# Splitting the load of the first weight matrix into eight, and turning the loop over the first eight Q tiles inside out

**Trace summary.** One profiled execution on the slowest core, in us unless ns is written; L12 is line 12 of the kernel. 1 busy time (PEld: TensorE's weight loads), 2 busy tenths in 40 slices (PEclk: granted clock), 3 DMA queues, 4 the chain that ended last, 5 costly groups with the idle time before them and its releaser, 6 DMA issues.

```text
span 427.3 us, 4388 instructions; the slowest of 8 cores (423.6 to 427.3 us)
## 1 busy us (share of the span) xinstructions
PE 341.3 (80%) x1488; PEld 148.6 (35%) x1488; DVE 186.5 (44%) x353; ACT 108.8 (25%) x159; POOL 12.1 (3%) x20
## 2 busy tenths in 40 slices
PE   0049999999999999999999958699999465668620
PEld 0014444444444444444354524244444121122100
DVE  0003444444444444333665535643321756785571
ACT  0000000000000000001223313637351547297972
POOL 5000000050000000000000000000000000000000
PEclk9999999999999999999999989899999756666665
DMA  7999950079000000004990000002443266013338
GB/s 82 162 166 165 154 90 0 2 91 153 3 0 2 0 2 0 0 2 115 318 352 4 0 1 2 1 0 100 98 132 66 99 148 147 2 50 147 145 136 310
DMA packets 33430, 36.80 MB, mean 86 GB/s; under 512 B 19712, under 2 KB 23936, under 8 KB 33408
## 3 DMA queue, kind: packets, MB, share of 16 engines
q0 software_dynamic: 9792, 11.28, 19.0%
q1 hardware_dynamic: 23616, 25.24, 18.9%
HBM read 31.02 MB, written 12.58 MB: 102 GB/s over the span
## 4 chain that ended last, share of the span: by engine, by line
PE 61%; DVE 12%; ACT 10%; DMA 8%; issue 7%; DVEq 0%; POOL 0%; ACTq 0%; SPq 0%; POOLq 0%
PE ps L286 39%; PE ps L386 13%; DMA wb<-wq 6%; DVE negmax_s L407 5%; ACT probsT L360 5%; PE ps L559 2%; PE ps L347 2%; ACT a_roll L491 2%; DMA af<-abf 2%; PE ps L535 1%; PE ps L573 1%; ACT HT L682 1%; DVE ps L401 1%; DVE stream L622 1%; PE ps L547 1%
## 5 line engine op out<-in xcount | busy, mean ns | idle before, releaser
L286 PE MATMUL ps<-xf,wb 128*128 128x512 bf16 x512 | 113.1, 385 | 27.7 <-DMA wb<-wq 27.7
L286 PEld LDWEIGHTS ps<-xf,wb 128*128 128x128 bf16 x512 | 50.6, 99 | 89.7 <-issue 30.9
L347 PE MATMUL ps<-Qf,Kf 128*128 128x512 bf16 (+3 forms) x320 | 61.5, 353 | 7.8 <-ACT probsT L360 6.9
L386 PE MATMUL ps<-V_bf,probsT 128*128 128x512 bf16 x272 | 60.9, 386 | 4.2 <-DVE stream L432 4.2
L286 PE MATMUL ps<-wb,xf 128*128 128x512 bf16 x256 | 55.4, 379 | 0.0
L360 ACT ACT_TABLE_LOAD x1 | 1.3, 1283 | 200.1 <-DVE negmax_s L407 200.1
L300 DVE TENSOR_SCALAR Qf<-ps,bqT_s 128x512 bf16<-128x512 f32 x32 | 24.0, 750 | 62.3 <-PE ps L286 62.3
L347 PEld LDWEIGHTS ps<-Qf,Kf 128*128 128x128 bf16 x320 | 30.1, 99 | 39.5 <-issue 11.9
L386 PEld LDWEIGHTS ps<-V_bf,probsT 128*128 128x128 bf16 x272 | 26.8, 99 | 37.8 <-issue 7.6
L304 DVE TENSOR_SCALAR Kf<-ps,bkT_s 128x512 bf16<-128x512 f32 x32 | 24.0, 751 | 31.2 <-PE ps L286 31.2
L308 DVE TENSOR_TENSOR V_bf<-ps,bvb_s 128x512 bf16<-128x512 f32 x32 | 22.1, 692 | 33.0 <-PE ps L286 33.0
(11 more groups left out here) (59 smaller groups left out, 146.9 us busy)
## 6 DMA issues: line engine op xcount, KB each, us to landing
stream<-x SPq DMA_DIRECT2D x1, 8192.0 KB, 29.3
z<-stream SPq DMA_DIRECT2D x16, 512.0 KB, 4.1
xf<-xt POOLq DMA_DIRECT2D x4, 1024.0 KB, 32.4
abf<-a_roll SPq DMA_DIRECT2D x16, 256.0 KB, 2.0
wb<-wq POOLq DMA_DIRECT2D x1, 2048.0 KB, 24.8
wb<-wk POOLq DMA_DIRECT2D x1, 2048.0 KB, 53.4
wb<-wv POOLq DMA_DIRECT2D x1, 2048.0 KB, 18.9
bvb_s<-bvb POOLq DMA_DIRECT2D x1, 256.0 KB, 53.7
```

The source lines that it names most:

```text
L286: ins = t.matmul(ps[:, bank * 512:(bank + 1) * 512], lhsT, rhs, start=(kc == 0), stop=(kc == NDC - 1))
L347: ins = t.matmul(ps[:, boff + soff: boff + soff + sw], Kf[:, kc * T + jc * 128: kc * T + jc * 128 + 128], Qf[:, kc * T + jc * 128 + soff: ...
L386: ins = t.matmul(ps[:, boff + vt * 512: boff + vt * 512 + 512], probsT[:, COFF[jc] + (it - jc) * 128: COFF[jc] + (it - jc) * 128 + 128], V ...
```

**Old kernel.**

| | us |
|---|---|
| median of 3 runs | 430.71 (429.67 to 463.83) |
| profiled execution, its own time | 428.83 |
| its span, slowest core | 427.3 (cores 423.6 to 427.3) |
| TensorE busy with matmuls | 341.3 (80%) |
| VectorE busy | 186.5 (44%) |
| ScalarE busy | 108.8 (25%) |
| mean granted TensorE clock of the cores | 0.903 to 0.910 |

**Task.**

```python
# x: (8, 2048, 1024) float32; weights 1024 x 1024; biases left out here
queries, keys, values = x @ Wq, x @ Wk, x @ Wv
logits = jnp.einsum('bik,bjk->bij', queries, keys)      # causal mask
probs = jax.nn.softmax(logits, axis=1) / 32             # over i
x = layernorm(x + (x + probs @ values))
s = x @ Win                                             # 1024 -> 64
g = (relu(s[..., None] * W1 + b1) * W2).sum(-1) + b2    # 64 x 16
out = layernorm(x + g @ Wout + bout)
```

**Patch.** The one DMA of Wq becomes eight, one for each 128-row piece, each with a semaphore of its own; they stand in the same place of the same queue. TensorE computes the first eight tiles (Q, tokens 0 to 511) with the contraction outside: for each piece `kc` it waits for that piece of Wq and then issues one matmul into each of the eight banks. Their completions are signalled in the same order as before, all in the last piece. From tile 8 on the loop is as it was. The number, shapes and operands of the matmuls and the bytes loaded stay the same.

```diff
-    sWq, sWk, sWv, sBv = sem("sWq"), sem("sWk"), sem("sWv"), sem("sBv")
+    sWqC = [sem(f"sWqC{c}") for c in range(NDC)]
+    sWk, sWv, sBv = sem("sWk"), sem("sWv"), sem("sBv")
...
             g.dma_start(out=xf3[:, :, 0:512], in_=xt3[:, :, 0:512]).then_inc(sXf[0], 16)
-            g.dma_start(out=wb03, in_=wq3).then_inc(sWq, 16)
+            for c in range(NDC):
+                g.dma_start(out=wb03[:, c:c + 1, :],
+                            in_=wq3[:, c:c + 1, :]).then_inc(sWqC[c], 16)
             g.dma_start(out=xf3[:, :, 512:1024],
                         in_=xt3[:, :, 512:1024]).then_inc(sXf[1], 16)
...
         @block.tensor
         def _(t):
-            t.wait_ge(sWq, 16)
+            t.wait_ge(sXf[0], 16)
+            for half in range(2):
+                for kc in range(4 * half, 4 * half + 4):
+                    t.wait_ge(sWqC[kc], 16)
+                    for q in range(8):
+                        ins = t.matmul(
+                            ps[:, q * 512:(q + 1) * 512],
+                            wb0[:, kc * D + q * 128: kc * D + q * 128 + 128],
+                            xf[:, kc * T: kc * T + 512],
+                            start=(kc == 0), stop=(kc == NDC - 1))
+                        if kc == NDC - 1:
+                            ins.then_inc(sT, 1)
             for q, (proj, a0, a1) in enumerate(qkv_tiles):
+                if q < 8:
+                    continue
```

**Predicted.** TensorE was taken as the bound from the end of its wait for Wq (27.66 us) through the projections. Of at most 10.5 us gained before the second stretch, 9.3 us were taken off: 421.4 us, range 418.5 to 427.0.

**Effect.** New time over old: 0.978, so faster.

The changed kernel takes 420.92 us (median of 8 runs, 420.42 to 421.44), the kernel before 430.68 us beside it; the ratio is 0.978, with a 95% interval of 0.9768 to 0.9792. It is faster by 9.8 us. The ratios leave out disturbed executions, such as the one of 463.83 us of the kernel before.

The account below looks back on a forecast made before the run.

Parts of the forecast that it names:

- The gain is capped at 10.5 us by the second stretch of tokens, which lands near 33 us.: At the 65th matmul: TensorE goes on at about 33.3 us instead of 43.8, 10.5 us gained at most, not 14.
- The first 64 matmuls follow the pieces and end near 29 to 30 us, so TensorE idles for 3 to 4 us.: First eight Q tiles: one piece's work remains after the last lands near 27.4 us; then 3 to 4 us idle.
- The idle time may bring the slow start back, up to 2.5 us.: TensorE before the 65th matmul: 3 to 4 us idle may make it start slowly again, costing up to 2.5 us.
- Of the 10.5 us, 9.3 are left.: Whole kernel: of at most 10.5 us gained at the projections, 9.3 us come off the time.
- Seven more issues of 0.90 us may cost the queue 0.5 to 1 us.: DMA queue of Wq: seven more issues run ahead of the transfers but may add 0.5 to 1 us.
- It ends slower if each small transfer adds 2 us that doesn't overlap.: Wq queue: eight small transfers add some 2 us each, second stretch near 49 us, time about 436 us; chance 0.05.
- Later stretches and weights come in time, and everything behind the projections only moves.: After the second stretch: later token stretches, Wk (59.5 us) and Wv cause no wait; the rest only shifts.

**Why the prediction was right, and where a step was off.**

The main cause of the measured 9.8 us: TensorE computes its first 64 matmuls while Wq is still loading. Its first matmul stands at 15.0 to 16.7 us instead of 25.5 to 27.9, and the first scores, right behind the projections, start at 185.8 us instead of 195.7 on average over the cores, 9.9 us sooner. With only the DMA split the kernel took 430.4 us, with only the loop turned inside out 430.6 us, beside 430.2 us for the kernel before: it is the two together, that is the overlap.

- *The gain is capped at 10.5 us by the second stretch of tokens, which lands near 33 us.* Right. The 65th matmul, the first that needs that stretch, stood at 32.3 to 33.3 us, and six of eight cores waited 0.3 to 1.9 us for it; on the other two TensorE's own work ended just as late. When TensorE's slow start was taken away by extra matmuls during the load, its first 64 real ones ended 2 us sooner and the 65th didn't move (32.8 to 33.5 us); when the wait for the second stretch was taken away too, it came at 29.1 to 30.7 us.
- *The first 64 matmuls follow the pieces and end near 29 to 30 us, so TensorE idles for 3 to 4 us.* This step was off. The first piece came only at 15.0 to 16.7 us, later than pieces 2 us apart imply (27.4 - 7 x 2 = 13.4 us), and the prediction left out of this end the slow start of 2.5 us, that is the first 12 matmuls at 0.427 us each instead of 0.216. From there TensorE ran its 64 matmuls with little or no wait in 15.5 to 16.9 us and ended at 31 to 33 us. So the idle time was 0 to 1.9 us, and two limits, the load and the work, met at 33 us. The forecast time hardly felt it, since the later of the two was right. That was in part luck: with the work 2 us longer, the same step would have moved the time.
- *The idle time may bring the slow start back, up to 2.5 us.* It didn't in the changed kernel: behind waits of at most 1.9 us the granted clock read 1.00 and 93 to 95 matmuls ran in the next 20 us. The price was real, though. With the slow start taken away by the extra matmuls, TensorE idled for 2.7 to 3.9 us before the 65th; the granted clock fell behind it on seven of eight cores (0.50 to 0.75 in the next 2 us), and the kernel took 423.85 us instead of 420.92.
- *Of the 10.5 us, 9.3 are left.* The 1.2 us taken off were for the slow start and the queue, and neither cost anything in the changed kernel. What made 9.9 us of the 10.5 was mostly another thing: the prediction counted from one late core, whose first matmul stood at 27.66 us, and over the eight cores that was 26.8 us on average. So that 9.3 lies so near to the measured 9.8 is partly luck.
- *Seven more issues of 0.90 us may cost the queue 0.5 to 1 us.* Mis-sized: an issue of a piece takes 0.53 us (4.27 us for eight), the landings stayed where they were (the middle two stretches of tokens at 36.0 us on average, before at 36.3), and the split alone took 430.4 us, ratio 1.0007.
- *It ends slower if each small transfer adds 2 us that doesn't overlap.* Not for Wq. The Trainium skill (DMA: Bandwidth & Descriptors, "Anatomy of one DMA — SWDGE (gpsimd) path") gives each transfer a fixed cost of about 2.0 us, most of it the confirmation that its last byte has landed. Taken as a serial cost, that would by the page's figure be an estimate of 14 us for seven more transfers; with the split alone the kernel took 430.4 us against 430.2, so here transfers back to back on one queue hide it. But pieces aren't always free: with the first stretch of tokens cut into eight of 128 KB as well, between the pieces of Wq, the second stretch landed at 36.7 to 39.3 us and the kernel took 427.8 us.
- *Later stretches and weights come in time, and everything behind the projections only moves.* Nearly. TensorE waited for no later load: behind the 65th matmul the projections run without a gap. Of 9.9 us at the first scores, 9.8 us arrive in the median. In the profiled execution alone the rest was 1.7 us longer (231.5 against 229.7 us, mean of the cores). On core 0 a lower granted clock in the feed-forward part shows. Two matching stretches of that part, 40 to 60 us after its first matmul, first of the kernel before (its slowest core, 1), then of the changed one (its slowest core, 0):

```profile
370.20:390.20 20.00, 13.74 (x39) 4.59 (x38) 12.09 (x28) 14.02 (x22) 0.00 (x0) 0.74 0.27 106
```

```profile
359.50:379.50 20.00, 15.91 (x36) 4.64 (x34) 10.79 (x26) 14.13 (x23) 0.00 (x0) 0.50 0.16 65
```

Fewer matmuls take more busy time at a clock of 0.50 instead of 0.74, and this core's tail is 3 us longer (233.4 against 230.4 us); core 1 of the changed kernel has 0.74 in its own stretch and a tail of 230.0 us. Which of the two, the clock or the tail, is the cause was not tested. With the split alone, which moved nothing, the tail was 231.7 us on average. So it varies by 2 us between executions even so, and whether an earlier start makes it longer stays open.

**What to carry to other kernels.**

Where an engine waits for a whole operand that is consumed in pieces, split the load and put the pieces outside in the loop, both together; one alone did nothing here (430.4 and 430.6 us against 430.2). The gain isn't the time of the loop that you pull forward, but the distance to the next thing that is still loading: look for it behind the operand in the same queue before summing up. And shortening the work in front of such a wait gains nothing by itself; here it turned 2 us of work into idle time, after which TensorE ran slow and the kernel lost 3 us. With the wait gone as well, the same shorter work took 419.3 us.

**What the runs showed of the hardware.**

- TensorE's slow pace shows in the trace as one matmul of 512 columns every 0.427 us, and the fast one as one every 0.216 us (704 in 152.1 us). At the very start the granted clock reads 1.00 all the same; only after later idle times did it read 0.50. The Trainium skill (TensorE: Matmul & The Clock Gate, "Back-to-back issue gap") gives N / 1.2 ns at the low clock and N / 2.4 + 2.5 ns at the high one as the gap of isolated matmuls, which for 512 columns is 426.7 and 215.8 ns; the trace agrees with both. For a stream of weight loads and matmuls the same section gives about 131 ns at 512 columns; this trace, which is such a stream, doesn't agree: it stays at 216 ns.
- Waits of up to 1.9 us between matmuls left the clock at 1.00 in the changed kernel; idle times of 2.7 to 3.9 us brought it down on seven of eight cores, for the next 2 to 6 us. The length of the wait alone doesn't tell: with both loads in pieces, a wait of 2.43 us between two pieces left the pace as it was (8 matmuls in 1.89 us), and with the wait for the second stretch gone as well, one of 2.41 us was followed by 0.50. The eighth core kept 1.00 behind 3.4 us.
- Cutting 4 MB of float32 weights into eight transfers left the queue's speed as it was (137 to 144 GB/s over the first 33 us on the eight cores, before 136 to 143); cutting 2 MB of float32 x as well and alternating the two (119 to 135 GB/s) took 4 to 6 us more until the next stretch had landed.
